# Half a gate product moved across a slot boundary of an AdaLN, gated-linear-attention and mixture-of-experts kernel

## The diff under test

The first half of block 1's gate product, `("G", 1, 0)`, is no longer made at the head of slot 1. TensorE makes it in slot 0, behind the low-rank product of block 1 and ahead of the second key-value half. The list of units, which gives the order of the turns and of the banks, is changed in the same way. The product keeps its bank (`work[0]`), its operands and its reader, and the other engines' instructions keep their order. The other blocks are left as they were.

```diff
@@ unit_order
     for s in range(NBLK):
         b, h = s - 1, s - 2
-        put("G", s, 0)
+        if s != 1:
+            put("G", s, 0)
         put("G", s, 1)
         put("V", s, 0)
@@
             put("WO", b, 0)
         if s + 1 < NBLK:
             put("LR", s + 1, 0)
+        if s == 0:
+            put("G", 1, 0)
         if b >= 0:
             put("WO", b, 1)
@@ TensorE's stream
                     if s == 0:
                         pe.wait_ge(ld_wgate, 16)
-                    project(("G", s, 0), wgate_sb, 0, hT)
+                    if s != 1:
+                        project(("G", s, 0), wgate_sb, 0, hT)
                     if b >= 0:
                         scores_first(b, 0, KC)
@@
                     key_values(s, 0)
                 if s + 1 < NBLK:
                     low_rank(s + 1)
+                if s == 0:
+                    project(("G", 1, 0), wgate_sb, 0, hT)
                 if s < NBLK:
                     key_values(s, 1)
```

## The program it belongs to

```python
mod = (silu(c) @ wmod).reshape(2, 6, 1, -1)            # shifts, scales and gains
h = layernorm(x) * (1 + ca) + sa
# gated linear attention, 16 heads of 16 channels, chunks of 64 tokens
q, k, v = heads(h @ Wq), heads(h @ Wk), heads(h @ Wv)
gk = heads(log_sigmoid(h @ Wg1 @ Wg2 + bg2) / 16)
G = cumsum(gk, within a chunk)
# per chunk: o = (q exp G) @ S + tril(qh kh^T) @ v ;  S = S exp(G_last) + ks^T @ v
o = o * rsqrt(mean(o * o) + eps) * norm_w
g = h @ Wgate
x = x + ga * ((o * (g * sigmoid(g))) @ Wo)
h = layernorm(x) * (1 + cb) + sb
# router over 8 experts, the best 2 of each token; each expert and one shared
# expert: silu(h @ up1) * (h @ up2) @ down
x = x + gb * (experts + sigmoid(h @ shared_gate) * shared)
```

## The kernel as it stood

| | before |
|---|---|
| median of three runs | 441.76 us (441.0 to 442.19) |
| profiled execution | 442.69 us, span 441.0 us |
| mean granted TensorE clock | 0.962 |
| TensorE (PE) busy | 385.2 us, 87% of the span |
| VectorE (DVE) busy | 235.3 us, 53% |
| ScalarE (ACT) busy | 143.7 us, 33% |
| GpSimd (POOL) busy | 145.6 us, 33% |
| shares of the chain that ended last | PE 65%, DVE 10%, ACT 6%, issue 5%, DMA 4% |
| gate product, line 1370, `work<-hT,wgate_sb` | x32, 17.9 us, mean 675 ns |

### One profiled run, no edit

How to read it: one execution, slowest core, us unless ns; L and a number is a source line. 1 busy time by engine, 2 the same in 40 slices (tenths; PEclk the granted TensorE clock), 3 DMA queues, 4 the chain that set the end, 5 groups by cost and what they waited for, 6 DMA issues and landing times.

```text
span 441.0 us, 9797 instructions
## 1 busy us (share of the span) xinstructions
PE 385.2 (87%) x3833; PEld 232.8 (53%) x3834; DVE 235.3 (53%) x543; ACT 143.7 (33%) x296; POOL 145.6 (33%) x251
## 2 busy tenths in 40 slices
PE   3985989999899998986998998718999999999784
PEld 3344465574557556435644644503466666666353
DVE  3166666896689579213554731003255655655367
ACT  2565608434662503530213111001243333342000
POOL 8304103400610340010000077753037666667400
PEclk9999799999999999998999999956999999999898
DMA  8999400000000000590000023232023333321196
GB/s 263 294 292 256 142 3 3 1 4 4 1 1 4 1 1 5 173 288 30 0 0 1 1 98 110 100 113 70 25 74 117 102 107 91 112 70 50 33 338 231
DMA packets 32573, 39.83 MB, mean 90 GB/s; under 512 B 4231, under 2 KB 29202, under 8 KB 32532
## 3 DMA queue, kind: packets, MB, share of 16 engines
q1 hardware_dynamic: 29124, 30.74, 24.3%
q0 software_dynamic: 3408, 8.51, 5.5%
HBM read 23.24 MB, written 16.91 MB: 91 GB/s over the span
## 4 chain that ended last, share of the span: by engine, by line
PE 65%; DVE 10%; ACT 6%; another core or an unknown queue 6%; issue 5%; DMA 4%; SPq 1%; POOL 0%; DVEq 0%; POOLq 0%; ACTq 0%
PE work L1341 12%; PE at_ps L1686 11%; PE work L1370 5%; PE work L1351 4%; PE work L1707 4%; PE at_ps L1406 3%; PE work L1498 3%; PE work L1709 3%; PE work L1548 2%; PE at_ps L1370 2%; DMA arena<-ys_tokens 2%; PE at_ps L1670 2%; PE o_even L1461 1%; PE at_ps L1548 1%
## 5 line engine op out<-in xcount | busy, mean ns | idle before, releaser
L1351 PE MATMUL work<-sdn_sb,hs 128*128 128x256 f32 x192 | 49.3, 398 | 13.0 <-issue 8.8
L621 POOL DMA_INDIRECT ys_tokens<-er_pos,goal_u x39 | 40.9, 1049 | 45.1 <-DVE er_pos L1264 37.8
L592 POOL DMA_INDIRECT xs_sorted<-h2tok,pos_u x32 | 31.6, 989 | 72.6 <-DVE pos_u L955 63.2
L1686 PE MATMUL at_ps<-arena 128*128 x156 | 54.5, 472 | 0.4 <-ACT arena L847 0.4
L1027 DVE TENSOR_TENSOR hs<-work,hs 128x512 f32<-128x512 f32 (+1 forms) x24 | 16.6, 691 | 61.4 <-PE work L1341 47.6
L1351 PEld LDWEIGHTS work<-sdn_sb,hs 128*128 128x128 f32 x192 | 34.2, 190 | 27.9 <-issue 17.9
L641 ACT ACTIVATE hs<-work 128x512 f32<-128x512 f32 (+1 forms) x24 | 14.3, 596 | 99.8 <-PE work L1341 82.8
L555 POOL TENSOR_TENSOR sq<-sq,sg 128x512 f32<-128x512 f32 x8 | 10.0, 1274 | 99.1 <-issue 99.1
L1341 PE MATMUL work<-h2T,sup_sb 128*128 128x512 f32 x80 | 36.2, 599 | 0.7 <-ACT hs L641 0.4
L1686 PEld LDWEIGHTS at_ps<-arena 128*128 128x128 f32 x156 | 26.5, 190 | 14.9 <-issue 6.6
L851 ACT ACTIVATE arena<-at_ps 128x176 f32<-128x176 f32 x39 | 12.4, 318 | 57.7 <-PE at_ps L1686 43.0
(11 more groups left out here) (241 smaller groups left out, 752.2 us busy)
## 6 DMA issues: line engine op xcount, KB each, us to landing
xs_sorted<-arena SPq DMA_DIRECT2D x10, 526.0 KB, 11.9
h2tok<-xs_sorted SPq DMA_DIRECT2D x20, 263.0 KB
arena<-ys_tokens SPq DMA_DIRECT2D x8, 512.0 KB, 7.4
arena<-in_e_up SPq DMA_DIRECT2D x8, 352.0 KB, 5.7
x_sb<-in_x SPq DMA_DIRECT2D x4, 512.0 KB, 7.0
out_rows<-x_sb SPq DMA_DIRECT2D x16, 128.0 KB, 4.8
sup_sb<-in_s_up SPq DMA_DIRECT2D x2, 640.0 KB, 4.9
hs<-in_wmod SPq DMA_DIRECT2D x1, 1024.0 KB, 7.8
```

Of the source, the lines that this page charges most:

```text
L592: g.indirect_dma_start(out=xs_dram, out_offset=bass.IndirectOffsetOnAxis(ap=pos_u[:, k, t:t + 1], axis=0), in_=h2tok[:, t, :], in_offset=N ...
L621: g.indirect_dma_start(out=ys_dram, out_offset=bass.IndirectOffsetOnAxis(ap=goal_u[:, i:i + 1], axis=0), in_=yout[:, q % 2, u, :], in_offs ...
L1351: ins = t_.matmul(o[:, t * HID:(t + 1) * HID], hs[0:m, f, tk], sdn_sb[0:m, f, :], start=(f == 0), stop=(f == FTS - 1))
L1686: ins = t_.matmul(at_ps[2 + u % 2][:, 0:2 * FE], xT[:, u % 2, k * P:(k + 1) * P], eup[:, bass.ds(e, 1), k, :].rearrange("p a n -> p (a n)" ...
```

## Measured

The edit cost 0.53% of the run time.

| | before | after |
|---|---|---|
| median, 20 runs each | 441.75 us (437.1 to 446.69) | 443.04 us (440.39 to 446.28) |
| ratio after / before | | 1.0053, 95% interval 1.0029 to 1.0077 |
| profiled execution | 442.69 us, span 441.0 | 445.18 us, span 443.4 |
| mean granted clock of the profiled execution | 0.962 | 0.953 |
| PE busy | 385.2 us | 385.2 us |

The ratio leaves out executions that took over 1.5% more than the fastest of their kernel, which here are five of the 20 before and none of the 20 after. With all 40 executions the ratio of the means is 1.0030 (95% interval 1.0002 to 1.0058). The kernel is thus slower by 0.3 to 0.5 per cent: 1.3 us by the medians and by these means, 2.3 us by the ratio of the table. TensorE's busy time is the same to a tenth of a microsecond, although part of it ran at another clock; so the totals say little and the opening of slot 1 has to be read.

The account below looks back on a forecast made before the run. It took TensorE to be held by its instruction stream at the slot 0 to 1 hand-over, then by VectorE's gate-logits read. -0.25 + 1.7 - 1.2, about +0.3 us, gave 442.1 us, range 440.4 to 444.4.

Parts of the forecast that it names:

- the stall takes in the product for nothing: Slot 0, second-half key-value matmuls: the 3.98 us stall shrinks by the moved product's 1.7 us or so; the 3.46 us behind vanish.
- nearly none of the gain reaches the end: Head of slot 1: scores wait for VectorE's read of the gate logits, ending at 49.29; only 0.25 us gained.
- The price of the low clock: Between 49.3 and 55 us: two idle stretches likely bring low clock; 3.4 us of it costs 1.7 us.
- strongest case to the slower side: Clock low from 49.3 to 55, costing half of 5.7 us, later stall moving along: 444.4 us; slower had chance 0.32.
- the next stall swallows 1.2 us: Stall of 1.21 us inside the first from-chunk product can swallow a delay; counted as -1.2 us.
- within 0.3%: Whole kernel: outcome of no change, chance 0.49, against faster 0.19 and slower 0.32.

## Looking back

### Why the prediction had the mechanism right and its sum too low

**The main cause.** Half of a gate product was moved from the head of slot 1 into slot 0, where TensorE had stood idle for 3.98 us in the middle of its key-value matmuls. The kernel took 1.0053 of its time (1.0029 to 1.0077), or 1.0030 (1.0002 to 1.0058) with every execution counted. In three traces of it against two of the kernel before, the stretch from block 1's low-rank product to the first values product of slot 1 is 1.55 us longer on average (23.70 against 22.15 us). There TensorE waits at the scores until VectorE has read the gate logits. Before, it had the gate product to do meanwhile, at 1.2 GHz, which cost nothing; the scores and the second gate half behind it then ran at 2.4 GHz and took 3.4 us. Now it stands idle for 3.6 to 3.8 us, and the same work behind the wait, less eight score matmuls, takes 5.2 to 6.2 us at a clock that is low for most of it. With two spare products in the wait this work took 3.33 us again. With real work there, the second gate half ahead of the scores, and the moved product where the change puts it, the kernel took 0.994 of the time before (0.9904 to 0.9975; 0.9964, 0.9924 to 1.0003, with every execution counted), and its median was 441.27 us where that of the changed kernel on the same chip was 444.34.

**That the stall takes in the product for nothing: right.** The stall was 3.98 and 3.15 us in the two traces of before and 1.86, 1.31 and 1.30 in the three after, and the product ran in 1.98 us, where it had taken 3.46 and 3.78 at the head. The traces fit a stall for instructions. The DMA packets of the kernel before, in the window from 39.6 to 43.6 us that is the stall, are these (queue, kind: packets, MB, share of 16 engines): one packet of instructions among 963 of data, and the 9.6 us ahead of it have none.

```profile
q1 hardware_dynamic: 963, 0.98, 107.6%
q8 instruction: 1, 0.02, 2.2%
```

It also stands at one place of the stream in all traces: behind 8 low-rank and 36 key-value matmuls before, behind 8, 4 and 32 after, 44 in both, and so at another key-value matmul in the two kernels. That the packet's lateness is what held TensorE fits this, but no run has tested it. The Trainium skill, in "CRC Debugging", section "Comparing the Two Runs", speaks of the sequencer's instruction-refill DMAs, and gives their queue as 14; the profile's page shows packets of the kind instruction on queue 14 and on queue 8, and the one in the stall is on queue 8.

**That nearly none of the gain reaches the end, since VectorE's read of the gate logits ends the wait: right.** The forecast gave 0.25 us, with VectorE's chain where it was; the scores went on 0.66 us earlier on average (10.55 against 11.21 us behind the low-rank product). Of that, 0.42 us is there already when TensorE starts the gate logits (5.24 against 5.66 us on average): the stall ends 0.24 us earlier, and the key-value matmuls behind it run at full clock. With VectorE reading the gate logits before it scaled wo, the scores of the changed kernel went on 8.95 us behind the low-rank product, 1.96 us earlier than in its first trace, which shows that VectorE's order set this time.

**The price of the low clock: mis-sized.** The forecast took 1.7 us, for 3.4 us of low clock on the work behind the wait. The work behind the wait took 5.59 us on average instead of 3.37: 2.2 us more, and 2.8 us in the first trace, where the clock was low from about 43.3 to 53.5. The trace of before had already shown that the clock stayed low for 5.6 us after TensorE resumed; to count the whole of the short work behind the wait at the low clock was the reading that the rows asked for. The forecast's own strongest case to the slower side did that, and named 2.85 us.

The Trainium skill, "TensorE: Matmul & The Clock Gate", section "HAM oscillation — how this bites in real kernels", describes this pattern, with a wait for a DMA in place of one for VectorE: the wait lets the clock fall and the work behind it pays at half rate. The traces here agree, with a granted clock of 0.50 in the wait and behind it. The section tells of one long wait; here the clock also fell with two short ones close behind one another, of 1.58 and 1.90 us with the product in both places, and of 1.85 and 1.84 us with the gate logits read first.

**That the next stall swallows 1.2 us: wrong, and this is the step that cost the sum most.** The stall inside the first from-chunk product was 1.21 us before and 0.95 after in the first pair of traces, but 0.94 and 0.95 in the second pair, and 0.60 in the third trace after: it did not shrink by the delay. From the start of the second group of scores to the values product, the stretch that holds it, the two traces of before took 6.20 and 5.55 us and the three of after 5.54, 5.64 and 6.07. On average 0.13 us came back of the 1.2 that the forecast counted on, and that is less than two traces of one kernel differ. This stall was not slack that later work could lean on.

**The sum.** Forecast: -0.25 + 1.7 - 1.2 = +0.25 us. Measured in the traces: -0.66 + 2.22 - 0.13, and 0.12 for the from-state product (1.81 against 1.70 us), +1.55 us. That is near the 1.3 us of the medians, and within the interval of the ratio, 1.3 to 3.4 us. The whole time of 443.04 us is within the range that was given, 440.4 to 444.4, but "within 0.3%", the likeliest outcome of the forecast, did not come by the ratio of 1.0053. By the medians, 1.0029 of each other, the outcome lies on the edge of it.

**Mostly low clock moved, not low clock added.** In this stretch the clock was low for 6.8 us in both traces of before, and for 10.2, 6.8 and 6.8 us in the three of after: it moved from work that had time to work that had none. Whether the kernel as a whole has more of it is open. On one chip the mean granted clock was 0.9533 over ten executions after the change and 0.9578 over 23 before; over the first 20 after the change it was 0.9593, which is as high as in 35 executions of the kernel before on another occasion (0.9594).

**What stays open.** Reading the gate logits before scaling wo made the unchanged kernel 0.9948 of its time (0.9915 to 0.998), and its trace, of an execution 4 us above its median, shows no place where that was saved. So part of what VectorE's order does to the whole is not understood. The second gate half ahead of the scores was run on the changed kernel alone, so what that order is worth by itself is not known. Two spare-work kernels (the product in both places, 1.004; two spare products in the wait, 1.0035) were not faster. The opening of the first, 22.37 us, is no gain on the mean of before, 22.15, but neither does it explain the loss. The opening of the second is 20.56 us, 1.6 us less than that mean; it has a new stall of 1.74 us in slot 2 and takes 44.33 us from the low-rank product of block 2 to that of block 3, where the two traces of before took 41.00 and 43.03 us, so that the gain is lost there.

### What to carry to other kernels

Before filling a stall with work from behind it, look at what that work was hiding: if a wait for another engine ends at a fixed time behind it, the work was free where it stood, and its place becomes idle time in front of work that is not free. Here TensorE also did that work at the low clock. Something else can be moved into the wait as well, as with the second gate half here, which gave the time back. When the gain of a spare-work experiment fails to reach the end, compare stretch by stretch: both kernels with spare instructions here had a stall further on that no other kernel had.

### What the runs showed that I had not expected

- Two short idle stretches near each other can do to the clock what one long one does. With 1.58 us and 1.90 us of idle time, their ends 5.7 us apart and work between them for most of that, the granted clock was 1.00 until 49.1 and 0.50 behind it (windows of the kernel with the product in both places):

```profile
47.10:49.00 1.90, 0.02 (x4) 0.01 (x1) 1.56 (x3) 1.88 (x2) 0.12 (x1) 1.00 0.04 10
49.10:52.40 3.30, 3.30 (x42) 1.47 (x50) 0.00 (x0) 0.92 (x2) 0.00 (x0) 0.50 0.56 122
```

- Between 91 and 103 us the eight traces without spare matmuls have no stall of 0.8 us or more, though the order at the head of slot 1 differs among them. With four spare matmuls on TensorE there is one of 0.91 us, and with eight spare ones, 50 us behind them, one of 1.74 us with nearly idle DMA queues:

```profile
q8 instruction: 2, 0.03, 2.5%
```

This is all that the DMA queues moved in the 5.4 us ahead of the stall of 1.74 us.

- Executions of one unchanged kernel spread over 437.1 to 446.69 us, and two traces of the kernel before differ by 1.1 us in the opening of slot 1 alone. One trace of each kernel gave 1.58 us with no means to tell it from that spread.
